# Expert 1's first layer as split products, an earlier split, a fetch by layer and three wake products

### What is the reference?

```python
x = x + 0.5 * _L0_ffn_ref(_layernorm(x, axis=-1), ...)

# inside _L0_ffn_ref; xf is 256 x 128 per core, We1[e] 128 x 512, We2[e] 512 x 128
logits = jax.nn.relu(xf @ Wr1 + br1) @ Wr2 + br2
gates = jax.nn.softmax(logits, axis=-1)
tg, ti = jax.lax.top_k(gates, K)
tg = jax.nn.softmax(tg / K, axis=-1)
out = jax.nn.silu(xf @ Ws1 + bs1) @ Ws2 + bs2
for e in range(E):
    h = jax.nn.silu(xf @ We1[e] + be1[e]) @ We2[e] + be2[e]
    w = jnp.sum(tg * (ti == e), axis=-1)
    out = out + w[:, None] * h
```

### What was edited?

The first layer of expert 1 is no longer plain in the first mixture. Its split is put first in VectorE's order, ahead of `gate_top`, and every later split moves by one place; the split of expert 0, which only the second mixture reads, is now the last of them. Expert 3's weights are fetched in two parts like those of experts 1 and 2, and the first layers of 1, 2 and 3 are fetched ahead of the second layers of 1, 2 and 3. ScalarE's tanh of the logits comes after the second pair instead of the first. TensorE issues three short wake products on `ones_r` (`late`) where it issued one.

```diff
--- before.py
+++ after.py
@@ -47,19 +47,19 @@
 MU_BY_DVE = (0, 0)
 
 
-PLAIN_FIRST = (0, 1)
+PLAIN_FIRST = (0,)
 
 
 AHEAD = (0,)
 
 
-FIRST_SPLITS = [2, 3, 4, 5, 6, 7, 8, 0, 1]
+FIRST_SPLITS = [1, 2, 3, 4, 5, 6, 7, 8, 0]
 
 
 SECOND_SPLITS = list(range(1, LAST))
 
 
-BY_LAYER = (0, 1, 2)
+BY_LAYER = (0, 1, 2, 3)
 
 
 def is_split(j):
@@ -315,7 +315,8 @@
             sp.dma_start(early[:, :], early_in).then_inc(early_loaded, 16)
             sp.dma_start(raw(1, 1), w_in_all[:, 1, 0:I]).then_inc(w1_loaded[1], 16)
             sp.dma_start(raw(2, 0), w_in_all[:, 0, I:2 * I]).then_inc(w_loaded[0], 16)
-            sp.dma_start(raw(1, 2), w_in_all[:, 2, 0:I]).then_inc(w1_loaded[2], 16)
+            for q in BY_LAYER[2:]:
+                sp.dma_start(raw(1, q), w_in_all[:, q, 0:I]).then_inc(w1_loaded[q], 16)
             for q in BY_LAYER[1:]:
                 sp.dma_start(raw(2, q), w_in_all[:, q, I:2 * I]).then_inc(w_loaded[q], 16)
             for q in range(len(BY_LAYER), Q):
@@ -439,7 +440,7 @@
                 for j in range(PAIRS):
                     act.wait_ge(f_z, j + 1)
                     hidden_of(j).then_inc(f_h, 1)
-                    if j == 0:
+                    if j == LOGITS_TANH_AT:
                         gate_tanh_logits(0)
                     if j == DIFF_AT[0]:
                         gate_tanh_diff(0)
@@ -732,33 +733,33 @@
                 dve.wait_ge(early_loaded, 16)
                 router_hidden(0)
                 copied_split()
+                first_split(0)
                 gate_top(0)
-                first_split(0)
+                first_split(1)
                 gate_softmax(0)
-                first_split(1)
+                first_split(2)
                 gate_weights(0)
                 dve.wait_ge(gate_half, 1)
                 take(0)
-                first_split(2)
+                first_split(3)
                 take(1)
-                first_split(3)
+                first_split(4)
                 gate_rows(0)
                 take(2)
                 second_low(0)
-                first_split(4)
+                first_split(5)
                 take(3)
                 take_bias()
                 second_low(1)
-                first_split(5)
+                first_split(6)
                 take(4)
                 second_low(2)
-                first_split(6)
+                first_split(7)
                 second_low(3)
                 take(5)
-                first_split(7)
+                first_split(8)
                 second_low(4)
                 take(6)
-                first_split(8)
                 second_low(5)
                 second_low(6)
                 take(7)
@@ -1362,10 +1363,11 @@
 
 
 
-WARM = {"a": (0, 3), "n": 2, "r": (9, 12), "l": 11, "c": 11, "h": 12, "m": 17, "start": 7, "late": 1, "x": 2}
-
-
-
+WARM = {"a": (0, 3), "n": 2, "r": (9, 12), "l": 11, "c": 11, "h": 12, "m": 17, "start": 7, "late": 3, "x": 2}
+
+
+
+LOGITS_TANH_AT = 1
 DIFF_AT = [4, 2]
 HIGH_AT = {2 * q + 1: q for q in SECOND_SPLITS}
 WT_AT = [5, 3]
```

### What did one profiled run look like?

The page is one execution under the profiler, slowest core; times in us unless marked ns, Lnnn a source line. Parts: engine busy times, 40 slices in busy tenths (PEclk is TensorE's granted clock), DMA queues, the critical chain, the costliest instruction groups (busy, mean ns, idle before and its releaser), DMA issues.

```text
span 99.7 us, 1973 instructions; the slowest of 8 cores (97.5 to 99.7 us)
## 1 busy us (share of the span) xinstructions
PE 92.0 (92%) x688; PEld 86.1 (86%) x688; DVE 74.1 (74%) x263; ACT 65.1 (65%) x141; POOL 9.4 (9%) x24
## 2 busy tenths in 40 slices
PE   5879999999999999999998999999999979989680
PEld 5758899999999999889988999999999977877470
DVE  6534883947399789877875995788799888874871
ACT  3360868558636854767728878777777838867860
POOL 2000000009200000019800000000000000030000
PEclk9999999999999999999999999999999999999997
DMA  2989999994000000000000000283000000000001
GB/s 57 154 220 308 336 291 321 336 321 166 0 3 0 7 0 0 0 0 0 7 0 0 3 0 0 41 234 103 0 0 0 7 0 0 0 0 0 3 0 53
DMA packets 2905, 7.40 MB, mean 74 GB/s; under 512 B 328, under 2 KB 976, under 8 KB 2768
## 3 DMA queue, kind: packets, MB, share of 16 engines
q1 hardware_dynamic: 2608, 6.96, 23.4%
q10 hardware_dynamic: 288, 0.33, 1.2%
HBM read 7.15 MB, written 0.14 MB: 73 GB/s over the span
## 4 chain that ended last, share of the span: by engine, by line
PE 81%; DVE 9%; DMA 3%; ACT 3%; issue 2%; DVEq 0%; ACTq 0%
PE y L1117 15%; PE z L1050 8%; PE z L1052 8%; PE z L1051 8%; PE y L1037 5%; PE z L1058 4%; DMA x_res<-x 3%; PE y L1050 2%; PE y L1051 2%; PE y L1052 2%; PE SA L1073 2%; PE y L1213 2%; PE z L1148 1%; DVE xh L569 1%; PE z L1281 1%
## 5 line engine op out<-in xcount | busy, mean ns | idle before, releaser
L428 ACT ACTIVATE hidden<-z,early_params 128x256 f32<-128x256 f32 x72 | 29.9, 471 | 15.4 <-PE z L1052 12.8
L1050 PE MATMUL z<-xT_hi,w_hi 128*128 128x256 f32 x64 | 19.2, 299 | 0.0
L1052 PE MATMUL z<-xT_hi,w_lo 128*128 128x256 f32 x64 | 18.0, 281 | 0.0
L1051 PE MATMUL z<-xT_lo,w_hi 128*128 128x256 f32 x64 | 17.9, 280 | 0.0
L1117 PE MATMUL y<-w_raw,hidden 128*128 128x128 f32 x136 | 16.5, 275 | 0.0
L1117 PEld LDWEIGHTS y<-w_raw,hidden 128*128 128x128 f32 x136 | 15.9, 192 | 0.1
L1050 PEld LDWEIGHTS z<-xT_hi,w_hi 128*128 128x128 f32 x64 | 12.1, 189 | 0.2 <-issue 0.2
L1051 PEld LDWEIGHTS z<-xT_lo,w_hi 128*128 128x128 f32 x64 | 12.1, 189 | 0.1
L1052 PEld LDWEIGHTS z<-xT_hi,w_lo 128*128 128x128 f32 x64 | 12.1, 188 | 0.0
L778 DVE TENSOR_TENSOR h_lo<-hidden,h_hi 128x512 fp32r<-128x512 f32 x14 | 9.7, 689 | 2.1 <-ACT h_hi L457 1.8
L1037 PE MATMUL y<-w_hi 128*128 128x256 f32 x53 | 7.6, 291 | 0.0
(11 more groups left out here) (267 smaller groups left out, 194.5 us busy)
## 6 DMA issues: line engine op xcount, KB each, us to landing
w_raw<-w SPq DMA_DIRECT2D x6, 512.0 KB, 11.1
side_params<-side SPq DMA_DIRECT2D x1, 1285.0 KB, 15.6
w_raw<-w SPq DMA_DIRECT2D x5, 256.0 KB, 6.6
w_bc<-w_rows SPq DMA_DIRECT2D x1, 512.0 KB, 5.1
w_bc<-w_rows SPq DMA_DIRECT2D x1, 384.0 KB, 5.7
w_raw<-w ACTq DMA_DIRECT2D x1, 256.0 KB, 4.5
out<-x_res SPq DMA_DIRECT2D x2, 64.0 KB, 1.6
x_res<-x ACTq DMA_DIRECT2D x1, 64.0 KB, 3.2
```

Of the source, the lines that this page charges most:

```text
L428: last = act.activation(h_of(q, i + n2), z[j % Z_BANKS][:, n2 * TOK:(n2 + 1) * TOK], ACT.Silu, bias=bias1(q, i + n2))
L1050: pe.matmul(dst, hi, m_hi, start=start, stop=False)
L1051: pe.matmul(dst, hi, m_lo, start=False, stop=False)
L1052: return pe.matmul(dst, lo, m_hi, start=False, stop=stop)
```

### What were the times without the change?

| quantity | value |
|---|---|
| time, median of 3 runs | 102.62 us (101.39 to 102.85) |
| profiled execution, its own time | 101.54 us |
| its span (slowest core, core 2) | 99.7 us |
| spans of the 8 cores | 97.9, 99.6, 99.7, 99.6, 99.5, 99.4, 97.5, 99.6 us |
| TensorE busy | 92.0 us (92%) |
| VectorE busy | 74.1 us (74%) |
| ScalarE busy | 65.1 us (65%) |
| TensorE's share of the chain that ended last | 81% |

### Did it help?

Change in run time: -0.44%.

Over 40 executions of each kernel the changed one takes 101.29 us (median; 99.98 to 103.33), the one before 101.73 us. The ratio is 0.9956, 95% interval 0.9941 to 0.9971. The three executions known before the change (median 102.62 us) were a high sample of the kernel before: two of them are among those eight.

The account below looks back on a forecast made before the run. TensorE was taken as the bound, its products following without a gap from 9.99 us on core 2. From 102.6 us, 1.6 us for the wake products and 0.1 us for expert 1's products gave 100.9 us, range 99.9 to 102.6 us.

Parts of the forecast that it names:

- 1.6 us from the clock: TensorE's first four expert products: two more wake products should bring most cores to full clock in time, 1.6 us each.
- 0.1 us from the products: Expert 1's first layer on TensorE: split pairs for plain ones, net of the split on VectorE, counted as 0.1 us.
- base: The time of the kernel before from which the forecast subtracted its gains, 102.6 us.
- The split's price: VectorE before the gates: one split of 1.1 us, hidden on core 2, up to half a microsecond late at full clock.
- The forecast's own 0.3 us for the shorter products: Expert 1's first layer on TensorE: two pairs become cheaper as split products, 0.3 us before the split's price.
- The gates and the fetch: Gates come a little later but their readers have slack; fetch by layer moves the same bytes, delaying nothing waited for.
- Filling the idle time as the lever: TensorE before its first transpose: two more wake products fill about 0.4 of 0.91 us idle, bringing most cores up.

### Why was the prediction right or wrong?

**The outcome.** The forecast was 100.9 us, from 99.9 to 102.6, with 55% for a change within 2%. The measured 101.29 us lies in the range and the change, 0.44%, within 2%. But the sum behind it, 1.6 us from the clock and 0.1 us from the products, had its terms the wrong way round, and its base was too high.

**The main cause of the outcome.** The two pairs of expert 1's first layer are shorter as split products than as plain ones. What counts is a core whose TensorE clock rises late: such a core runs its first four expert products in about 1.91 us, an early one in 1.03 us, and the late cores end last. On a late core the second layer starts 2.37 us after the first expert's second pair begins, where it took 2.67 us: 0.3 us. From the second layer's start to its end the core takes 87.0 us with either kernel, and the slowest span went from 99.7 to 99.3 us. With the early split and the products in place but the wake products left as they were, the kernel took 0.9971 of the time before (0.9950 to 0.9992), and the slowest core ended at 99.5 us for 99.8 us (medians); the whole change takes 0.9956 (0.9941 to 0.9971). With the split made early but plain products used, the late core was back at 2.67 us and the time at 101.70 us. Of the 0.44 us between the medians, 0.3 us are thus accounted for.

**The split's price, forecast as zero to half a microsecond of waiting and a net of 0.1 us.** The mechanism was right: 1.1 us of split hides behind half-speed products on late cores, where `w_lo` was ready 0.5 us before it was read. On early cores TensorE waited for it until 9.16 us and reached the second layer 0.1 us later than before. The weighing was wrong: the time is that of the late cores, so their 0.3 us counts in full, and the early cores' loss counts for nothing. The term of 0.1 us should have been 0.3 us. The forecast's own 0.3 us for the shorter products was right, though the two figures that it set side by side are not of one kind: 2.84 us for three plain pairs is a duration up to the modelled end of the last product, 2.22 us for three split pairs runs from start to start, and their difference would give 0.4 us for two pairs. From start to start the plain pairs take 2.67 us, 0.89 us each, and the difference to 0.74 us gives 0.3 us.

**The gates and the fetch, forecast as without effect.** That held as far as it was tried: early split and fetch by layer with plain products gave 101.70 us beside 101.59 us before, in four executions. That the time from the second layer to the end stayed 87.0 us also speaks for it.

**The wake products, forecast at 1.6 us.** This step failed. What was said of a single core holds: an early core runs the first four expert products in 1.03 us and not 1.91 us, and ends about 1.4 us sooner. But the forecast that two more short products "should bring most cores up" did not come true, as most were often up already. The trace that it was read from had two early cores of eight; over 29 executions of that kernel 135 of 232 cores ended early (before 98.75 us), and with three short products and nothing else changed, run beside it, 60 of 96. These shares, 58% and 63%, are too close to tell apart. Such shares also differ from one time and chip to another: in a later series 36 of 96 cores of the kernel before ended early. And the sum took the gain as if all eight cores came up, though the next sentence said that one missing core takes most of it away. In 40 executions of the changed kernel 218 of 320 cores ended before 98.75 us (median 97.9) and 102 after it (median 99.3), and in 38 of the 40 at least one core was late. The two executions in which all eight were early took 99.98 and 100.08 us. That is the size of gain that was forecast, and it came twice in forty; the kernel before had such an execution too, 100.18 us, one in 29. Alone on the kernel before, the three wake products gave 1.0006 (0.9980 to 1.0031). Whether they add anything to the split products stays open: the intervals with one and with three overlap.

**Filling the idle time as the lever.** Also wrong as a cause that suffices. With five short products in the changed kernel and the holes around the transposes filled as well, seven cores were early in the profiled execution and one, with no idle time left there, was still late, and it held that execution's end at 99.4 us; each of the ten executions had one to three late cores, and the time was 101.36 us, beside 101.71 us for the kernel before. Two cores with the same work up to 5.6 us parted there. What makes one core late and the other early is open. The Trainium skill, "TensorE: Matmul & The Clock Gate", Part 1, says that the activity monitor's windows run free of the kernel's start, so that the number of half-speed products varies from run to run. The traces agree that it varies between cores and executions of one kernel: the forty executions of the changed kernel had from none to five late cores. The phase of the monitor itself is in no row here, so it is not shown that this is the reason.

**The base.** The forecast subtracted from 102.62 us, the median of three executions. The median of forty is 101.73 us; the same sum would give 100.0 us from there, 1.3 us below the result. So it is luck that 100.9 us lay near it: forecast was a gain of 1.7 us, measured were 0.44 us. Two of the three executions, 102.62 and 102.85 us, belong to a group of eight in forty from 102.59 to 103.19 us; of the changed kernel's forty only one, 103.33 us, took so long, and one more beside the forty, 102.61 us. In the executions of this length whose core times are on record one core alone ended at 100.8 to 101.5 us. What delays it, and whether the change makes it rarer, was not tested.

### What carries over to other kernels?

Where the slowest of eight cores counts, a change that raises each core's chance of a good start is worth the chance that all eight have it. With two thirds of the cores early, and if the cores start independently, that is an estimated 0.68 (218 of 320) to the eighth power, about 5%; measured were 2 of 40. A single profiled execution says little of such a chance: the one before had two early cores of eight, where 135 of 232 were early over many. Price a change first on the kind of core that ends last, and on the others only to see that they stay ahead. A split that hides behind slow products on one core can be the critical path on another: look at one core of each kind. And subtract like from like: the start of one group of products from the start of the next, not a start from an end.

### What did the runs show of the hardware?

- The same wake work gave different clocks on cores of one execution: with five short products and the holes around the transposes filled, seven cores ran four products in 1.03 us and one in 1.91 us. With four long wake products and no short ones, all eight took 1.81 to 1.91 us.
- The column of the granted clock does not show this half speed. On core 5 after, from 7 to 9 us, it reads 1.00 while the products of that stretch run at 1.2 GHz by their duration; the last figure but two of this line (core's stretch, engines' busy time, clock, DMA share, GB/s) is that clock:

```profile
7.00:9.00 2.00, 2.00 (x6) 1.55 (x6) 1.03 (x5) 0.41 (x1) 0.00 (x0) 1.00 0.94 277
```

Busy time hides it as well: TensorE is busy 2.00 of 2.00 us at half speed. Only the duration of one operation tells, 1.91 against 1.03 us for the same four.
